# First weights in two loads, later position loads, joined scans, and the feed-forward matmuls inside the branches of a state-space, attention and feed-forward block

### Which function is being tuned?

```python
# x: (1, 2048, 256); layernorm without weights
x = layernorm(x + mamba(x))            # 512 inner channels, 16 states each, 4 taps
x = layernorm(x + attention(x, ctx))   # 16 heads of 16, 1601 keys, distance bias, mask
x = layernorm(x + lstm_like_ffn(x))    # one step: f, i, c gates, then tanh(x wo + c uo + bo)

# mamba
proj, gate = split(x @ W_in.T)
u = silu(causal_conv(proj, conv_w) + conv_b)
dt, B, C = split(u @ W_x.T)
delta = softplus(dt @ W_dt.T + dt_bias)
h[l] = exp(delta[l] * A) * h[l-1] + delta[l] * B[l] * u[l]      # per channel and state
y = (sum over states of h * C + D_skip * u) * silu(gate)
out = y @ W_out.T
# attention: softmax with 1 added to the sum of exponentials, then W_o
# ffn: c = sigmoid(f) * c0 + sigmoid(i) * tanh(g);  out = tanh(x @ wo.T + c @ uo.T + bo)
```

### What does the change do?

- The first half of the input weights comes in two loads, the first 128 columns and the other 384, each with its own semaphore; the first product waits for the first load alone.
- The loads of the key positions and slopes move from ScalarE's queue to SyncE's, behind the weights of delta. ScalarE does one Silu of a single column at that place, and GpSimd sets the column of ones first.
- The core's own scans go over two blocks of channels at once, 514 elements. Each block gets one column ahead: zero in dA, the entering state in dBu, so that the scan restarts by itself. The states are copied one by one into dBu (two small copies for each group of two states instead of one), and the products with the gated C of the last three states also go by two blocks.
- TensorE's feed-forward part moves from behind the two branches into both of them. Adding the residual and projecting the first three groups of heads move up into the loop of the last group, behind tiles 7, 9, 10 and 11; the residual now starts the accumulation.

The diff, cut to its core (what is left out of the feed-forward part moves unchanged):

```diff
                 sp.dma_start(xT_own[:], io["xT_own"].rearrange("(k p) n -> p k n", p=P)).then_inc(xl0, 16)
-                sp.dma_start(w_in[:, :, 0:DI], io["WinT"][:, 0:DI].rearrange("(k p) n -> p k n", p=P)).then_inc(xwl, 16)
+                for i, (lo, hi) in enumerate(((0, P), (P, DI))):
+                    sp.dma_start(w_in[:, :, lo:hi], io["WinT"][:, lo:hi].rearrange("(k p) n -> p k n", p=P)).then_inc(
+                        xwl[i], 16)
                 load_x(1)
                 load_x(2)
...
                 sp.dma_start(w_dt[NX:NX + 1, :], io["dt_bias"].unsqueeze(0)).then_inc(wdl, 16)
+                sp.dma_start(posall[:], io["kpos"].broadcast_to([P, S2])).then_inc(pl, 16)
+                sp.dma_start(poswin[:], io["kpos_windows"]).then_inc(pl, 16)
+                sp.dma_start(slopes[:], io["slopes"]).then_inc(pl, 16)
                 load_x(3)
...
+                        if kind == "in" and c == 0:
+                            pe.wait_ge(xwl[min(m, 1)], 16)
...
-                act.dma_start(posall[:], io["kpos"].broadcast_to([P, S2])).then_inc(pl, 16)
-                act.dma_start(poswin[:], io["kpos_windows"]).then_inc(pl, 16)
-                act.dma_start(slopes[:], io["slopes"]).then_inc(pl, 16)
+                act.wait_ge(s["ones_set"], 1)
+                act.activation(warm[:], ones[:], ACT.Silu)
                 act.wait_ge(tl, 32)
                 taps(0)
...
-        dA = at("dA", [P, OB, DB, CH], DA_AT)
-        dBu = at("dBu", [P, OB, DB, CH], DBU_AT)
-        h = at("h", [P, HB, DB, CH], H_AT)
+        dA = at("dA", [P, OB, DB, 1 + CH], DA_AT)
+        dBu = at("dBu", [P, OB, DB, 1 + CH], DBU_AT)
+        h = at("h", [P, HB, DB, 1 + CH], H_AT)
...
+        CUTS_OF = [((0, 2), (2, 4))] * LAST[0] + [((0, 2), (2, 4))] * len(LAST)
+        SCANS_TO = [0]
+        for n in range(NS):
+            SCANS_TO.append(SCANS_TO[n] + len(CUTS_OF[n]))
...
-                        act.activation(dA[:, n % OB, d, :], ssm["delta"][:, d, :], ACT.Exp,
+                        act.activation(dA[:, n % OB, d, 1:], ssm["delta"][:, d, :], ACT.Exp,
...
-                    pool.tensor_tensor(dBu[:, n % OB], ssm["du"][:], spread(Bb, n), ALU.mult).then_inc(
+                    pool.tensor_tensor(dBu[:, n % OB, :, 1:], ssm["du"][:], spread(Bb, n), ALU.mult).then_inc(
...
+                        if g == G - 1 and t == 7:
+                            for qt in range(LT):
+                                pe.matmul(o_ps[qt], keep["ident"][:], x1[:, qt, :], start=True, stop=False,
+                                          skip_group_check=True)
+                            pe.wait_ge(keep["ffn_loaded"], 16 * FFN_LOADS)
+                        if g == G - 1 and t in (9, 10, 11):
+                            out_proj(t - 9)
...
                     assert k == until, (g, k, until)
                     if g == G - 1:
                         for t in (KT - 2, KT - 1):
                             values(g, t)
-                        pe.wait_ge(keep["ffn_loaded"], 16 * FFN_LOADS)
-                        out_proj(0)
                         pe.wait_ge(s["den_inv"], LT * (G - 1))
                         head_sums([g])
-                        out_proj(1)
-                        out_proj(2)
+                        out_proj(g)
+
+                def feed_forward():
+
+                    w, last = keep["w"], len(FFN) - 1
+                    pe.wait_ge(s["row_set"], 1)
+                    pe.wait_ge(s["on_done"], LT * G)
+                    for t in range(LT):
+                        pe.matmul(h_ps[t][:, 0:D], onerow[:], keep["bo"][:], start=True, stop=False, skip_group_check=True)
+                    for k in range(DK):
                         for t in range(LT):
-                            pe.matmul(o_ps[t], keep["ident"][:], x1[:, t, :], start=False, stop=False,
-                                      skip_group_check=True)
-                        out_proj(g)
+                            pe.wait_ge(s["x2_done"], t + 1)
+                            mm = pe.transpose(x2T_ps[k][:, t * P:(t + 1) * P], x2[:, t, k * P:(k + 1) * P],
+                                              keep["ident"][:])
+                        mm.then_inc(s["x2T_in"], 1)
+                    for r, (m, j) in enumerate(ORDER):
+                        for k in range(DK):
+                            pe.wait_ge(s["x2T_done"], k + 1)
+                            mm = pe.matmul(gate_ps[r][:, 0:CH], w[:, j, k, m * P:(m + 1) * P], x2T[:, k, :], start=(k == 0),
...
+                    feed_forward()
...
-                        out_part(hC if i == 0 else h[:, n % HB], k, stop=(n == NS - 1 and k == DB - 1))
+                        pe.wait_ge(s["prod_done"], 2 * i + k // 2 + 1)
+                        out_part(hC if i == 0 else h[:, n % HB, :, 1:], k, stop=(n == NS - 1 and k == DB - 1))
...
-                w, last = keep["w"], len(FFN) - 1
-                pe.wait_ge(s["row_set"], 1)
-                pe.wait_ge(s["on_done"], LT * G)
-                for t in range(LT):
-                    pe.matmul(h_ps[t][:, 0:D], onerow[:], keep["bo"][:], start=True, stop=False, skip_group_check=True)
...
                     lo, hi = GROUPS[g][0], GROUPS[g][-1] + 1
                     dve.wait_ge(s["h0_in"], g + 1)
-                    dve.tensor_copy(h0[:, lo:hi, :], h0_ps[:, lo:hi, :]).then_inc(s["h0_done"], 1)
-
-                def own_scan(n, d):
-                    dve.wait_ge(s["step_done"], DB * n + d + 1)
-                    if d == 0:
+                    for n in range(lo, hi):
+                        if n >= OB:
+                            dve.wait_ge(s["scan_done"], SCANS_TO[n - OB + 1])
+                        dve.tensor_copy(dBu[:, n % OB, :, 0], h0_ps[:, n, :]).then_inc(s["h0_done"], 1)
+
+                def own_scan(n, i):
+                    lo, hi = CUTS_OF[n][i]
+                    flat = lambda t: t[:, lo:hi].rearrange("p d c -> p (d c)")
+                    dve.wait_ge(s["step_done"], DB * n + hi)
+                    if i == 0:
                         dve.wait_ge(s["dbu_done"], n + 1)
-                        dve.wait_ge(s["h0_done"], GROUP_OF[n] + 1)
+                        dve.wait_ge(s["h0_done"], n + 1)
                         if n >= HB:
                             dve.wait_ge(s["hc_done"], 2 * (min(n - HB, LAST[0] - 1) + 1))
-                    dve.tensor_tensor_scan(h[:, n % HB, d, :], dA[:, n % OB, d, :], dBu[:, n % OB, d, :],
-                                           h0[:, n, d:d + 1], ALU.mult, ALU.add).then_inc(s["scan_done"], 1)
-
-                def gated(i, d):
-
-                    n = LAST[i]
-                    dve.wait_ge(s["scan_done"], DB * n + d + 1)
+                    dve.tensor_tensor_scan(flat(h[:, n % HB]), flat(dA[:, n % OB]), flat(dBu[:, n % OB]),
+                                           dA[:, n % OB, lo, 0:1], ALU.mult, ALU.add).then_inc(s["scan_done"], 1)
+
+                def gated(i, k):
+
+                    n, ds = LAST[i], slice(2 * k, 2 * k + 2)
+                    dve.wait_ge(s["scan_done"], SCANS_TO[n] + k + 1)
                     dve.wait_ge(s["c_gated"], i + 1)
                     if i == 0:
                         dve.wait_ge(s["y_done"], LAST[0] + 1)
-                    out = hC[:, d, :] if i == 0 else h[:, n % HB, d, :]
-                    dve.tensor_tensor(out, h[:, n % HB, d, :], Cg[i][:, d, :], ALU.mult).then_inc(s["prod_done"], 1)
+                    out = hC[:, ds] if i == 0 else h[:, n % HB, ds, 1:]
+                    dve.tensor_tensor(out, h[:, n % HB, ds, 1:], Cg[i][:, ds], ALU.mult).then_inc(s["prod_done"], 1)
...
+                        dve.memset(dA[:, :, :, 0:1], 0.0).then_inc(s["start_set"], 1)
...
                     for n, first in enumerate(SCANS_AT):
-                        if p == first:
-                            own_scan(n, 0)
-                            own_scan(n, 1)
-                        if p == first + 2:
-                            own_scan(n, 2)
-                            own_scan(n, 3)
-                for d in range(DB):
-                    own_scan(LAST[0], d)
-                for d in range(DB):
-                    gated(0, d)
+                        if p in (first, first + 2) and (p - first) // 2 < len(CUTS_OF[n]):
+                            own_scan(n, (p - first) // 2)
+                for k in range(2):
+                    own_scan(LAST[0], k)
+                for k in range(2):
+                    gated(0, k)
                 state_out(len(GROUPS) - 1)
                 for i in (1, 2):
-                    for d in range(DB):
-                        own_scan(LAST[i], d)
-                        gated(i, d)
+                    for k in range(2):
+                        own_scan(LAST[i], k)
+                        gated(i, k)
...
```

More of the change, by code:

```diff
@@ L102, in prepare @@
         kpart = sb("kpart", [P, KB, 3, 512], BF16)
+        warm = sb("silu_table_in", [P, 1])
         minus = sb("minus_ident", [P, P], BF16)
```

(61 more changed lines are left out.)

### What did one profiled run look like?

How to read it: one execution, slowest core, us unless ns; L and a number is a source line. 1 busy time by engine, 2 the same in 40 slices (tenths; PEclk the granted TensorE clock), 3 DMA queues, 4 the chain that set the end, 5 groups by cost and what they waited for, 6 DMA issues and landing times.

```text
span 463.7 us, 7043 instructions; the slowest of 8 cores (457.6 to 463.7 us)
## 1 busy us (share of the span) xinstructions
PE 397.5 (86%) x2678; PEld 240.6 (52%) x2681; DVE 378.2 (82%) x470; ACT 309.6 (67%) x462; POOL 128.9 (28%) x91
## 2 busy tenths in 40 slices
PE   3999976747599999999999999999759789988975
PEld 2454332345566666665666665588414344544554
DVE  0899779999998999999999999995698777772523
ACT  1576897698886979696969788613114556677623
POOL 0001000000076466666666666700000072000000
PEclk9999998967799999999999999999976899999979
DMA  7574301024170010101010100995309852000000
GB/s 177 144 213 156 84 0 48 21 68 58 20 147 2 2 37 11 45 1 47 1 47 1 47 0 2 193 137 88 102 0 120 106 168 82 2 1 1 1 3 23
DMA packets 19584, 27.90 MB, mean 60 GB/s; under 512 B 7093, under 2 KB 14085, under 8 KB 19142
## 3 DMA queue, kind: packets, MB, share of 16 engines
q1 hardware_dynamic: 16782, 22.79, 22.9%
q0 software_dynamic: 1136, 3.58, 3.2%
q10 hardware_dynamic: 1632, 1.06, 0.9%
HBM read 23.28 MB, written 4.12 MB: 59 GB/s over the span
## 4 chain that ended last, share of the span: by engine, by line
PE 38%; DVE 19%; issue 9%; ACT 3%; POOL 2%; DMA 1%; SPq 0%; DVEq 0%; POOLq 0%; ACTq 0%
PE tiled_ps L1197 9%; DVE weighted L1466 9%; PE pv_ps L1317 6%; PE sum_ps L1213 5%; DVE half L1499 5%; PE exp_ps L1286 5%; DVE h L1481 4%; PE max_ps L1262 4%; PE out_ps L1234 3%; ACT PT L1097 2%; PE h_ps L1227 1%; PE gate_ps L1445 1%; PE max_ps L1306 1%; POOL hC L1137 1%; DMA scratch_qd<-qpart 1%
## 5 line engine op out<-in xcount | busy, mean ns | idle before, releaser
L1466 DVE TENSOR_TENSOR weighted<-tiled_ps,duT 128x1024 f32<-128x1024 f32 x112 | 129.9, 1211 | 6.8 <-PE tiled_ps L1197 6.4
L1197 PEld LDWEIGHTS tiled_ps<-ident,decay 128*128 128x128 f32 x888 | 98.3, 143 | 50.9 <-ACT decay L1055 36.6
L1055 ACT ACTIVATE decay<-S,A 128x896 f32<-128x896 f32 x120 | 114.7, 1034 | 4.1 <-PE tiled_ps L1197 2.6
L1197 PE MATMUL tiled_ps<-ident,decay 128*128 128x128 f32 x888 | 113.8, 280 | 2.3 <-PEq L189 2.1
L1097 ACT ACTIVATE PT<-exp_ps 128x512 f32<-128x512 f32 (+1 forms) x104 | 55.6, 599 | 40.9 <-PE exp_ps L1286 40.8
L1499 DVE TENSOR_REDUCE half<-max_ps 128x1 f32<-128x802 f32 x64 | 60.1, 986 | 18.1 <-PE max_ps L1262 17.6
L1213 PE MATMUL sum_ps<-weighted,Bm 128*2 128x512 f32 x448 | 58.3, 592 | 6.3 <-DVE weighted L1466 6.3
L1481 DVE TENSOR_TENSOR_SCAN h<-dA,h,dBu 128x256 f32<-128x256 f32 x64 | 48.9, 801 | 1.6 <-DVE h L1472 1.4
L1137 POOL TENSOR_TENSOR hC<-h,C_spread 128x512 f32<-128x512 f32 x26 | 33.3, 1281 | 55.6 <-DVE h L1481 55.6
L1262 PE MATMUL max_ps<-Kg,Qg 99*128 99x401 bf16 x128 | 36.3, 371 | 10.5 <-DVE half L1499 5.5
L1286 PE MATMUL exp_ps<-Qg,Kg 102*128 102x256 bf16 (+1 forms) x208 | 36.5, 287 | 2.8 <-ACT PT L1097 2.1
(11 more groups left out here) (196 smaller groups left out, 510.4 us busy)
## 6 DMA issues: line engine op xcount, KB each, us to landing
Kg<-scratch_kd SPq DMA_DIRECT2D x24, 200.1 KB
scratch_kd<-kpart SPq DMA_DIRECT2D x6, 384.0 KB, 4.0
B_spread<-scratch_bcd SPq DMA_DIRECT2D x8, 256.0 KB, 3.7
xT<-in_xT_before SPq DMA_DIRECT2D x4, 451.0 KB, 9.4
C_spread<-scratch_bcd SPq DMA_DIRECT2D x7, 256.0 KB, 3.5
mask_first<-in_mask SPq DMA_DIRECT2D x1, 1601.0 KB, 12.8
ctx<-in_ctxT SPq DMA_DIRECT2D x3, 512.0 KB, 8.6
w_in<-in_WinT SPq DMA_DIRECT2D x2, 512.0 KB, 9.9
```

The costliest lines, as they stand in the source:

```text
L1055: act.activation(E[:, q % EB, d, :], S[:, d, p * SW:(p + 1) * SW], ACT.Exp, scale=A[:, d, n:n + 1]).then_inc(s["exp_done"], 1)
L1197: mm = pe.transpose(tiled[p % TB][:, j, d * P:(d + 1) * P], E[:, (SPANS * n + b * SPANS // NB) % EB, d, at:at + P], keep["ident"][:])
L1466: dve.tensor_tensor(W[:, p % WB], tiled[p % TB][:], duT[:, 2 * i:2 * i + 2, :], ALU.mult).then_inc(s["mult_done"], 1)
```

### What were the times without the change?

| | us |
|---|---|
| median of 3 runs | 469.75 (466.74 to 470.66) |
| profiled execution, its own time | 465.45 |
| its span on the slowest core | 463.7 |
| busy: TensorE, VectorE, ScalarE, GpSimd | 397.5, 378.2, 309.6, 128.9 |
| VectorE busy from 95 to 285 us | 181.9 of 190 |
| TensorE busy from 95 to 285 us | 168.97 of 190 |
| DMA share 7 to 14 us | 0.99 |
| ScalarE's table loads at 9.63 and 21.26 us | 1.28 each |
| granted TensorE clock, 436 to 444.4 us | 1.00 |
| the same, 444.4 to 447.2, 447.2 to 451.5, 451.5 to 458.5 us | 0.57, 0.50, 0.99 |

### What was predicted before the run?

It took TensorE's wait for data to bound the start, VectorE the state stage, and one chain through all engines the end; 3.3 + 2 + 0.7 + 1 = 7 us less gave 463 us, range 458.5 to 468.

### What happened to the run time?

Run time went down by 0.78%.

The changed kernel takes 463.69 us (median of 7 runs, 462.59 to 465.63), the kernel before 467.71 us in the same comparison (7 runs, 464.81 to 470.66). The ratio is 0.9922, 95% interval 0.9893 to 0.9951: about 3.6 us less. The profiled execution took 462.59 us, 460.8 us of span on its slowest core (463.7 before).

What follows compares the result with a forecast made beforehand.

Steps and rivals of the forecast that it cites:

- The likeliest outcome by the chances: Whole kernel: faster had chance 0.58, within 1% had 0.35, slower had 0.07.
- an earlier start: Kernel start: first matmul near 5 us, second input there before the first product ends near 10.8; 3.3 us less.
- the joined scans: State stage: 26 joins save 0.13 to 0.2 us each, doubled state copies cost 1.1 us; counted as 2 us less.
- the end: Kernel end: x2's transposes 2.7 us earlier, 2 us back for 16 matmuls in the last heads' loop; net 0.7 us less.
- the clock: Kernel end: a shorter gap spares some of the clock's fall to 0.50, worth up to 2.6 us; counted as 1 us.
- The discount: State stage: the scans' saving of 3.4 to 5.2 us, with copies 1.1 us back, counted as 2 us, TensorE being close behind.
- The end's two terms: Kernel end: 2.7 us saved before x2's transposes, 2 us lost in the loop of the last heads.

### Why was the prediction right in its direction and half in its size?

**The result.** The forecast was 463 us, and 463.69 us came out. That the level fits so well is luck: the forecast drop was about 7 us from a median of 469.75, the measured one is 0.78%, about 3.6 us, from a median that was 467.71 this time. The likeliest outcome by the chances, faster by over 1%, did not come; within 1% did. Of the four terms of the sum, 3.3 us for an earlier start came out as about nothing, 2 us for the joined scans as 3.2, 0.7 us for the end as nothing, and 1 us for the clock as nothing.

**The main cause of the measured gain is the joined scans.** In the state stage, from the first to the last weighing, every core takes 171.6 to 172.2 us instead of 175.0 to 175.4: 3.2 us on the mean. With the joined scans alone in the kernel before, the stage takes 172.0 us; with the end's changes alone, 175.3. The mean spans of the cores say the same: 462.9 us on the mean before, 459.2 with the whole change, 459.2 with the joined scans alone, 462.8 with the end's changes alone. In the two profiled executions the cores' mean span falls by 2.2 us only, since the kernel before had a quick one there (461.5 us). Single executions differ in their first 120 us: from the end of the convolutions to the last of the prefix sums single cores took 67.1 to 69.7 us, over all the kernels.

**The scans were sized too small.** The prediction took 26 joins at 0.13 to 0.2 us, took off 1.1 us for doubled copies, and counted 2 us because TensorE is close behind. The discount was the wrong part: VectorE's wait for TensorE in this stage stayed at 6.4 us (core 1, both kernels), so all that VectorE saved shortened the stage. The copies cost 0.5 us (1.1 us for 7, 1.6 us for 14), not 1.1, since neighbours overlap. An undisturbed join saves 0.11 us (1.39 to 1.28), one beside GpSimd's work 0.21 us (1.83 to 1.62).

**The start was the step that failed.** It was priced at 3.3 us: first matmul near 5 us, the second input there before the first product is done near 10.8. The first matmul did come at 5.28 us on the mean (7.19 before), and the second input landed at 10.2 us (13.1 before). But the first product ended at 13.5 us (13.2 before), and the second input's product started at 13.30 us instead of 13.43. What failed is the length of the first product, which was taken to stay as it was. TensorE ran four of its 16 matmuls, waited 0.43 to 1.85 us (mean 1.15) for the other weights, and the 16 took 7.04 us without this pause, where the kernel before needed 6.02. They were longer because more of them ran at the lower clock (half speed, 1.2 GHz): the matmuls start 0.43 us apart up to the moment at which the trace's record of the full clock begins, and 0.22 us apart behind it, and this moment came at 12.8 us on the mean (11.8 before). An earlier first matmul only added slow ones. What sets the moment was not tested.

The positions, moved behind other loads, were not what the first weights waited for: with one load of the first weights and the positions still late, the first matmul came at 7.15 us. In the kernel before, the positions' queue had moved at most 0.22 of its 0.9 MB by the first matmul, the other queue 0.82 to 1.00 MB. What their move did take away was the wait for the second input, up to 1.16 us on three of eight cores before and none after. Over the cores of the kernels with the old start (22) the second input's product began at 13.8 us, over those with the new one (16) at 13.1; the spread between cores, 11.6 to 15.6 us, is larger, and the mean span is 459.2 us both with the whole change and with the joined scans alone. The Trainium skill ("DMA: Bandwidth & Descriptors", Queues, rings and completion order) says that a DMA engine takes turns between the queue rows it has work for; what this costs the first weights no run here shows, as the positions had hardly begun when they landed.

**The end's two terms cancel.** The loop of the last heads was to become 2 us longer, since 16 matmuls move into it. It became 2.2 us longer on seven cores (27.0 to 29.2 us from the last maximum to the last exponential). On the eighth, the slowest of this execution, it became 3.8 us longer; there the clock fell to 0.50 for about 3 us inside the loop, at 418.3 us. From the last exponential to x2's transposes 2.7 us were to be saved, and 2.3 us were (11.0 to 8.7). The net of 0.7 us came out as nothing, and with the end's changes alone in the kernel before it was nothing too, 2.2 us against 2.2 us.

**The clock's fall did not become cheaper.** A shorter gap behind the branch was to spare 1 us of it. The 16 matmuls of the feed-forward gates, which run at the lower clock in good part, took 5.44 us before and 5.45 us after, on the mean of the cores. In the kernel before, the matmuls that moved had filled TensorE's time while ScalarE and VectorE divide the last heads. Without them it was busy for 0.80 of 2.90 us (core 2), and on five of eight cores its clock fell to 0.50, the lower of its two levels, 1.2 GHz, before the last projection, not behind it. It stayed there for about 10 us on six cores, where the kernel before had about 7 us on seven. With the residual and the three projections put back behind the loop, and the gap behind the branch still gone, the clock stayed at 1.00 until 440.5 us (core 2) and was low for about 3 us on seven cores. The gates took 4.71 us, so 0.7 us of the forecast 1 us was spared after all; the loop lost its 2.2 us, and the two stretches behind it were 1.1 us shorter together than in the changed kernel. The term was undone by the move of these matmuls. The Trainium skill ("TensorE: Matmul & The Clock Gate", Part 1) puts it as "the default state is throttled, and activity releases the throttle"; the trace agrees, with 0.50 behind the idle 2.1 of 2.9 us and 1.00 where the same time was filled.

**Not all that grew at the end is the clock's.** The last projection, four matmuls, took 1.03 us before and 2.41 us after (core 2, first start to last end). On core 5, where the clock was still at 1.00, it took 1.89 us: most of the growth is the wait of its second half for VectorE's second division. The stretch from x2's transposes to the end became 0.5 us longer. Of this, 0.24 us pass between the first transpose and the first gate (1.39 us instead of 1.15, as the transposes now wait for the norm tile by tile), and 0.26 us behind the last product, where single cores took 5.72 to 6.24 us; the cause of that part stays open.

**What stays open.** The kernel with the projections put back took 458.44, 459.72 and 462.30 us, but its ratio to the kernel before has an interval from 0.967 to 1.0054. That it is faster than the changed one is shown by its stretches and by the spans of its cores (455.3 us on the mean of 30, against 459.2), not by a verdict on its time. The old and the new start differ by less than these runs can tell.

### What carries over to other kernels?

A gain is real where the engine that paces a stage gets shorter: joining two scans with a restarting column gave 3 us since VectorE paced its stage and its wait for TensorE did not grow. Before work is moved out of a tail into a loop, look at what it hides behind: here the 16 matmuls cost nothing while ScalarE and VectorE held the chain, and kept TensorE's clock up; in the balanced loop they cost 2.2 of their 3.5 us. A load split in two starts the first matmul earlier, but what counts is when the last part of the product ends, and an earlier start at the lower clock can be worth nothing.

### What did the runs show of the hardware?

- At the start TensorE ran matmuls of 128x259 f32 0.43 us apart, and 0.22 us apart from a moment between 9.7 and 14.9 us (44 cores of six kernels). The trace's record of the granted clock begins there, with 1.00; what a window shows ahead of it, also 1.00, is no reading. On the mean of the cores the moment came at 11.8 to 12.8 us, whether the first matmul came at 5.3 or at 7.8 us. What sets it was not tested.
- The same 16 matmuls took 6.1 to 7.6 us (mean 7.1, 15 cores) without the pause where they were split by one, and 5.1 to 6.8 us (mean 6.1, 29 cores) where they ran on end.
- Scans of 514 elements over two blocks with a zero factor at each block's first column took 1.28 us against 1.39 us for two of 256, where nothing else disturbed them.
- GpSimd's product with C over rows of 257 elements took 1.19 us, over rows of 256 it took 1.28 us; GpSimd does not set the pace, so the time does not show it.
